# Stores, roots and GpSimd work moved at the end of an attention layer that feeds a soft mixture of experts

**Trace summary.** The page is one execution under the profiler, slowest core; times in us unless marked ns, Lnnn a source line. Parts: engine busy times, 40 slices in busy tenths (PEclk is TensorE's granted clock), DMA queues, the critical chain, the costliest instruction groups (busy, mean ns, idle before and its releaser), DMA issues.

```text
span 827.2 us, 16651 instructions
## 1 busy us (share of the span) xinstructions
PE 795.5 (96%) x5162; PEld 692.0 (84%) x5162; DVE 688.1 (83%) x1343; ACT 646.0 (78%) x1300; POOL 195.5 (24%) x242
## 2 busy tenths in 40 slices
PE   8988888789999999999999999999999999999997
PEld 7757666577788888887988999999999999999997
DVE  8777889589999889989857888888898888587776
ACT  5866778586787787878669898888888888777775
POOL 0242111032233224532511413132222222000000
PEclk9999999999999999999999999999999999999999
DMA  9332230111222352223300202020302030266883
GB/s 291 135 102 78 77 101 26 52 52 65 96 96 90 127 193 100 90 78 126 117 1 15 89 2 102 0 101 0 101 0 101 0 101 0 101 225 209 282 291 114
DMA packets 55300, 81.23 MB, mean 98 GB/s; under 512 B 3408, under 2 KB 34000, under 8 KB 55120
## 3 DMA queue, kind: packets, MB, share of 16 engines
q1 hardware_dynamic: 55248, 80.59, 28.9%
HBM read 55.41 MB, written 25.17 MB: 97 GB/s over the span
## 4 chain that ended last, share of the span: by engine, by line
PE 74%; DVE 3%; ACT 1%; issue 1%; DVEq 0%; ACTq 0%
PE bank L1219 22%; PE bank L1263 16%; PE bank L1328 11%; PE bank L1105 9%; PE bank L1080 9%; PE bank L1211 3%; PE bank L1089 3%; PE bank L1070 1%; DVE run_min L2401 1%; PE bank L1125 0%; DVE neg_lt L2387 0%; PE bank L1115 0%; DVE disp_r L2421 0%; DVE comb L2410 0%; ACT squared L1994 0%
## 5 line engine op out<-in xcount | busy, mean ns | idle before, releaser
L1219 PEld LDWEIGHTS bank<-w_r,act_r 128*128 128x128 f32 x1536 | 199.3, 190 | 11.3 <-issue 1.0
L1219 PE MATMUL bank<-w_r,act_r 128*128 128x256 f32 x1536 | 202.7, 282 | 0.0
L1105 PE MATMUL bank<-disp_r,y_r 128*128 128x512 f32 x384 | 103.2, 405 | 1.0 <-DVE disp_r L2421 1.0
L1080 PE MATMUL bank<-yT_r,snT 128*128 128x512 f32 x384 | 100.7, 398 | 0.1
L2636 DVE TENSOR_TENSOR act_r<-act,act_r 128x512 fp32r<-128x512 f32 x112 | 83.7, 753 | 18.5 <-ACT act_r L1822 18.2
L1328 PE MATMUL bank<-eo_r,comb_r 128*128 128x258 f32 x768 | 92.1, 282 | 0.0
L1328 PEld LDWEIGHTS bank<-eo_r,comb_r 128*128 128x128 f32 x768 | 92.0, 189 | 0.0
L1263 PE MATMUL bank<-snT,w_op 128*128 128x512 f32 x336 | 87.7, 395 | 0.2 <-DVE act L2630 0.2
L1080 PEld LDWEIGHTS bank<-yT_r,snT 128*128 128x128 f32 x384 | 71.9, 189 | 18.3 <-issue 2.3
L1105 PEld LDWEIGHTS bank<-disp_r,y_r 128*128 128x128 f32 x384 | 67.7, 189 | 13.4 <-DVE disp_r L2421 1.4
L1822 ACT ACTIVATE act_r<-act 128x512 fp32r<-128x512 f32 x112 | 71.0, 634 | 10.1
(11 more groups left out here) (239 smaller groups left out, 1637.5 us busy)
## 6 DMA issues: line engine op xcount, KB each, us to landing
combine_scratch<-comb SPq DMA_DIRECT2D x64, 256.0 KB, 2.0
stage<-in_w SPq DMA_DIRECT2D x16, 1024.0 KB, 5.3
stage<-combine_scratch SPq DMA_DIRECT2D x4, 2048.0 KB, 9.1
snT<-combine_scratch SPq DMA_DIRECT2D x4, 2048.0 KB, 9.3
slots_eo<-in_x_t SPq DMA_DIRECT2D x8, 512.0 KB, 5.9
x_scratch<-stage SPq DMA_DIRECT2D x8, 512.0 KB, 4.6
x<-x_scratch SPq DMA_DIRECT2D x8, 512.0 KB, 4.0
x_d<-x_scratch SPq DMA_DIRECT2D x8, 512.0 KB, 9.6
```

The source lines that it names most:

```text
L1080: last = pe.matmul(bank[m % 2][:, :], snT[:, i, k, m * S:(m + 1) * S], yT_r[:, j, k, :], start=(n == 0), stop=(n == len(steps) - 1))
L1105: last = pe.matmul(bank[4 + k][:, :], y_r[:, i, t, k * P:(k + 1) * P], disp_r[h][:, j, t, :], start=(n == 0), stop=(n == len(fill_steps) - 1))
L1219: done = pe.matmul(bank[BH + 2 * f + c // 2][:, (c % 2) * D:(c % 2 + 1) * D], act_r[:, tile, a, c * S:(c + 1) * S], w2_r[:, w, j, :], star ...
```

**Timings so far.**

- median of 3 runs (lowest to highest): 827.84 us (827.05 to 830.64)
- the profiled execution: time, span: 829.05 us, 827.2 us
- TensorE matmul, weight load busy: 795.5 us (96%), 692.0 us (84%)
- VectorE busy: 688.1 us (83%)
- ScalarE busy: 646.0 us (78%)
- GpSimd busy: 195.5 us (24%)
- TensorE busy in the stretches 90 to 120, 120 to 150, 150 to 180 us: 25.89, 25.61, 24.49 us of 30

**Reference program.**

```python
# attention, per batch: 16 heads of 16; dots are divided by their row's length, there is no softmax
dots = einsum('bhid,bhjd->bhij', q, k)
norm = sqrt(sum(dots * dots, axis=-1))
attn = dots / maximum(norm, 1e-12) * norm_g + norm_b
out  = einsum('bhij,bhjd->bhid', attn, v)         # then w_out and b_out
x2 = x + layernorm(attention(layernorm(x)))

# soft mixture: 8 experts of 128 slots
xn = rmsnorm(layernorm(x2), norm_gamma)
sn = rmsnorm(slot_embeds, slot_norm_gamma)
logits   = einsum('bnd,esd->bnes', xn, sn)
dispatch = softmax(logits, axis=1)                # over the tokens
combine  = softmax(logits over all slots)         # over the slots
slots = einsum('bnd,bnes->besd', xn, dispatch)
eo    = gelu(slots @ w1 + b1) @ w2 + b2
out   = x2 + layernorm(combine @ eo)
```

**Change tried.** Six moves, none of which changes what is computed:

- In the loop over batches the store of x2 is queued ahead of the load of a later x, and after the loop the store of batch B-3 is queued ahead of the wait for y and the load that follows it.
- VectorE writes the last quarter of x2 ahead of the scaling of o, no longer between the two low parts of oT.
- The slots are multiplied by the two gammas on GpSimd, once; ScalarE then only rounds them, and GpSimd, not VectorE, makes their low part.
- In the last attention stage ScalarE keeps the second qT ahead of rounding oT.
- In the stretch behind it ScalarE does every square and root of batches B-2 and B-1 (but for the last layernorm) ahead of the first exponential; VectorE writes x2 of batch B-2 earlier and makes y of batch 1 and the first inverses later.
- In the same stretch TensorE issues the projection ahead of the first two dispatch transposes.

```diff
--- before.py
+++ after.py
@@ -611,20 +611,19 @@
                     b = 2 * it + u
                     sp.wait_ge(x_loaded, 16 * (b - 1))
                     alone(sp)
-                    sp.wait_ge(x2_ready, (b - 3) * NT)
+                    store_x2(b - 4)
                     load_x(b)
-                    store_x2(b - 4)
                     load_xT(b, u)
             def load_x2(b):
                 sp.dma_start(x2[:], x2_v[:, ds(b * NT, NT), :]).then_inc(x2_loaded, 16)
 
             sp.wait_ge(x2_stored, 16 * (B - 4))
             load_x2(0)
-            store_x2(B - 4)
+            for b in (B - 4, B - 3):
+                store_x2(b)
             sp.wait_ge(y_ready, 1)
             load_x2(1)
-            for b in (B - 3, B - 2):
-                store_x2(b)
+            store_x2(B - 2)
             attention_finished(sp)
             sp.wait_ge(x2_stored, 16 * (B - 1))
 
@@ -753,6 +752,14 @@
                     nc.gpsimd.tensor_tensor(part, part, scale_row.rearrange("p (s e) -> p e s", e=E)[:, h * EH:(h + 1) * EH],
                                             ALU.mult).then_inc(se_step, 1)
 
+            def apply_gamma(h):
+                for k in range(KD):
+                    pool.wait_ge(se_step, 5 + h * KD + k)
+                    alone(pool)
+                    cols = slice(h * EH * S, (h + 1) * EH * S)
+                    nc.gpsimd.tensor_scalar(seT[:, k, cols], seT[:, k, cols], both_gam[:, k:k + 1], 1.0,
+                                            ALU.mult, ALU.mult).then_inc(se_step, 1)
+
             keep_stats(2)
             rest_of_xT(2)
             for b in range(3, B):
@@ -763,6 +770,18 @@
                     pool.wait_ge(se_loaded, 64)
                     for h in range(HALVES):
                         scale_slots(h)
+                    for h in range(HALVES):
+                        apply_gamma(h)
+
+            def rest_of_slots(h):
+                for k in range(KD):
+                    pool.wait_ge(snT_hi, h * KD + k + 1)
+                    cols = slice(h * EH * S, (h + 1) * EH * S)
+                    nc.gpsimd.tensor_tensor(snT[:, 1, k, cols], seT[:, k, cols], snT[:, 0, k, cols].bitcast(F32),
+                                            ALU.subtract).then_inc(snT_ready, 1)
+
+            for h in range(HALVES):
+                rest_of_slots(h)
 
             def normalise_dispatch(b, m):
 
@@ -1154,11 +1173,11 @@
                 for h in range(KD):
                     spread_norms(b, h)
                 logits(0, 4, True)
+                logits(0, 5, True)
+                projection(b)
                 transpose_dispatch(0, 0, True)
-                logits(0, 5, True)
+                logits(0, 6, True)
                 transpose_dispatch(0, 1, True)
-                projection(b)
-                logits(0, 6, True)
                 transpose_dispatch(0, 2, True)
                 logits(0, 7, True)
                 transpose_dispatch(0, 3, True)
@@ -1365,9 +1384,9 @@
 
             def round_slots(h):
                 for k in range(KD):
-                    sc.wait_ge(se_step, 5 + h * KD + k)
+                    sc.wait_ge(se_step, 9 + h * KD + k)
                     cols = slice(h * EH * S, (h + 1) * EH * S)
-                    act_fn(snT[:, 0, k, cols], seT[:, k, cols], ACT.Copy, scale=both_gam[:, k:k + 1])\
+                    act_fn(snT[:, 0, k, cols], seT[:, k, cols], ACT.Copy)\
                         .then_inc(snT_hi, 1)
 
             def root_first():
@@ -1592,10 +1611,11 @@
                 if end and back:
                     square_x2(b - 2, 1, 2)
                 if back:
+                    if before_y:
+                        keep_qT(b, 1, False)
                     for h in range(KD):
                         round_oT(b - 1, first_back, not odd, it, h)
                 if before_y:
-                    keep_qT(b, 1, False)
                     round_yT(0, first=True, at=0)
                 if following and back:
                     round_xn(b + 1)
@@ -1693,28 +1713,23 @@
             def last_back_and_first_weights():
 
                 b = B - 1
-                square_proj(b - 1, begin=0, end=2)
-                exp_dispatch(0, 0, True)
+                square_proj(b - 1)
+                root_proj(b - 1)
                 for h in range(KD):
                     keep_o(b, h, False)
                 keep_norms(b)
-                exp_dispatch(0, 1, True)
-                square_proj(b - 1, begin=2, end=NT)
+                square_x2(b - 1, 0, NT)
                 for h in range(KD):
                     root_norm(b, h)
-                root_proj(b - 1)
-                exp_dispatch(0, 2, True)
+                root_x2(B // 2, B - 1)
                 for h in range(KD):
                     round_oT(b, False, True, 0, h)
-                for m in range(3, E):
+                for m in range(E):
                     exp_dispatch(0, m, True)
-                    if m in (3, 4):
-                        square_x2(b - 1, 2 * (m - 3), 2 * (m - 2))
                     if m >= 3:
                         round_dispatch(0, m - 3, True)
                     if m in (4, 5):
                         round_y(0, m - 4, True)
-                root_x2(B // 2, B - 1)
                 round_yT(1, first=True)
                 round_dispatch(0, E - 3, True)
 
@@ -2026,14 +2041,6 @@
                 dve.wait_ge(se_step, 3)
                 v.reciprocal(se_scale[:], se_scale[:]).then_inc(se_step, 1)
 
-            def rest_of_slots(h):
-                for k in range(KD):
-                    dve.wait_ge(snT_hi, h * KD + k + 1)
-                    cols = slice(h * EH * S, (h + 1) * EH * S)
-                    v.scalar_tensor_tensor(out=snT[:, 1, k, cols], in0=seT[:, k, cols],
-                                           scalar=both_gam[:, k:k + 1], in1=snT[:, 0, k, cols].bitcast(F32),
-                                           op0=ALU.mult, op1=ALU.subtract).then_inc(snT_ready, 1)
-
             def rest_of_wqkv(part):
                 cols = slice(D, 3 * D) if part else slice(0, D)
                 dve.wait_ge(wqkv_hi, part + 1)
@@ -2288,16 +2295,14 @@
                     add_proj(b - 2, 1, 2)
                 if following and back:
                     norm_x(b + 1, 0, NT // 2)
-                if before_y:
-                    rest_of_slots(0)
                 if end:
                     add_proj(b - 2, 2, 3)
                 if odd:
                     keep_sums(b, it)
                 if following and back:
                     norm_x(b + 1, NT // 2, NT)
-                if before_y:
-                    rest_of_slots(1)
+                if end:
+                    add_proj(b - 2, 3, NT)
                 if back:
                     scale_o(b - 1, 0)
                 if following and not back:
@@ -2313,11 +2318,8 @@
                     norm_x(b + 1, NT // 2, NT)
                 if back:
                     scale_o(b - 1, 1)
-                    rest_of_oT(b - 1, not odd, 0)
-                if end:
-                    add_proj(b - 2, 3, NT)
-                if back:
-                    rest_of_oT(b - 1, not odd, 1)
+                    for h in range(KD):
+                        rest_of_oT(b - 1, not odd, h)
                 if front and not back:
                     rest_of_second()
                     dve.wait_ge(consts_loaded, 16 * N_CONSTS)
@@ -2439,19 +2441,20 @@
                 keep_proj(b - 1, False)
                 keep_logits(0, 0, True)
                 times_q(b)
-                invert_sum(0, 0)
+                add_proj(b - 1, 0, 2)
                 keep_logits(0, 1, True)
-                make_y(1, False)
+                add_proj(b - 1, 2, NT)
                 clamp_norm(b)
                 invert_norm(b)
                 keep_logits(0, 2, True)
-                invert_sum(0, 1)
                 for h in range(KD):
                     scale_o(b, h)
                 keep_logits(0, 3, True)
                 for h in range(KD):
                     rest_of_oT(b, True, h)
-                add_proj(b - 1)
+                make_y(1, False)
+                invert_sum(0, 0)
+                invert_sum(0, 1)
                 keep_logits(0, 4, True)
                 invert_sum(0, 2)
                 fold_min(0, 1, True)
```

**Forecast.** During attention TensorE works nearly all the time, so its idle gaps were taken to count: 9.8 - 1.9 + 3.85 - 1.28 = 10.5 us, taken as 9.3 us, giving 818.5 us, range 813.5 to 825.

**Effect.** Run time went down by 1.7%.

| | before | after |
|---|---|---|
| median (lowest to highest) | 828.58 us (827.05 to 830.64) | 814.44 us (813.76 to 815.86) |
| ratio, 95% interval | | 0.983 (0.9803 to 0.9857) |
| span of the profiled execution | 827.2 us | 813.1 us |
| start of TensorE's first product into the slots | 180.25 us | 167.26 us |

The change makes the kernel 14.1 us faster. 13.0 us of that are there by the first product of dispatch and y (180.25 - 167.26) and 14.5 us by the spreading of the shifts in batch 1 (192.27 - 177.73); 14.2 us are left at the same product of the last batch (381.33 - 367.16), and from there on both kernels take the same time.

A forecast was written before the change was run, and what follows sets the result against it.

The forecast's parts named there:

- The five gaps close, 9.8 us: TensorE's five idle gaps ahead of the product of heads and queries were to close, saving 9.8 us.
- The early quarter costs 1.9 us back at gk: In the loop, the 0.48 us quarter of x2 was to delay scaling and gk's low part, costing about 1.9 us.
- At attention's end gk, qT and the table load give 1.03 + 1.54 + 1.28 = 3.85 us: Last batch: freeing gk, freeing y's transposes, and moving the table load from ahead of the norms save 3.85 us together.
- The late exponentials give 1.28 us back: Behind the projection, later exponentials make ScalarE's row longer than TensorE's work; one table load, 1.28 us, was deducted.
- GpSimd frees VectorE, nothing comes back: Last batch: the slots' low part leaves VectorE, freeing gk, 1.03 us; the sum deducted nothing for GpSimd's work.
- the haircut of 1.2 us: Summed gain of 10.5 us taken as 9.3 us, since other short chains lie close behind those removed.

**Why the prediction was right in direction and in its main mechanism, and short by a third in size.**

The forecast was 818.5 us (813.5 to 825), 9.3 us less than 827.84; measured were 814.44 us, 14.1 us less than the 828.58 us of the runs beside it.

**The main cause** is the store of x2. Before, `proj` was blocked until a store had landed that was queued behind a load of x and began only after the last quarter of x2, late in the batch. VectorE waited 2.65 to 3.21 us for it in each of five batches, and TensorE stood idle ahead of the product of heads and queries for 9.8 us in five gaps. With the store ahead of the load and the quarter ahead of the scaling, and nothing else changed, all five gaps closed and the kernel took 819.96 us beside 828.24: 8.3 us, the larger part of the gain. The queue order alone gave 6.8 us (821.41). It left 2.3 us of these gaps, because VectorE still waited 0.54 to 1.97 us for the store, and it opened 2.6 us of new ones (1.05, 0.85 and 0.73), because the displaced load of x came late, by 1.07 to 1.40 us; with the early quarter as well, which lets both transfers start sooner, neither was left. The early quarter alone was not run. It might close the same gaps by itself, so the share of each of the two moves is open; that the two together are the main cause is shown.

Step by step, against what had been forecast:

- *The five gaps close, 9.8 us.* Right: none is left.
- *The early quarter costs 1.9 us back at gk.* This is the step that was mis-sized. gk is an operand of attention that VectorE completes. The gaps ahead of it in the loop had been 0.34 us each; two of them grew, to 0.54 and 0.62 us, about 0.5 us in all. The forecast took 0.48 us from each batch as if VectorE's row were full; but just ahead of the scaling VectorE stood idle, waiting for TensorE, and that idle time took in most of the quarter. In three batches in a row it was 0.32, 0.57 and 0.31 us before and is 0, 0.17 and 0 us now, and the gaps at gk became 0.54, 0.34 and 0.62 us: the quarter came through only where the idle time was shorter than its 0.48 us.
- *At attention's end gk, qT and the table load give 1.03 + 1.54 + 1.28 = 3.85 us.* Nearly right: the three gaps gave 0.69 + 1.54 + 1.24 = 3.5 us. With qT put back behind the rounding the 1.53 us gap returned, so that order alone was its cause. With the old order of the whole stretch behind attention put back the 1.69 us gap returned. The Trainium skill, "ScalarE: Activation LUTs", section "What ACT_TABLE_LOAD costs", puts a switch at 2.66 us, 1283 ns of load and 1380 ns of drain. The load took 1.28 us here, and the next ACTIVATE started 0.02 us behind it (162.81 + 1.28, then 164.11). The next load started 0.03 us behind the ACTIVATE ahead of it (165.34 + 0.28, then 165.65). 1.24 us came back, so in this kernel the measurement decides for the load alone.
- *The late exponentials give 1.28 us back.* Wrong: they cost nothing measurable. The two gaps behind the projection were 1.23 and 0.73 us before and are 1.09 and 0.73 us now. Instead the new order also took away a gap of 1.19 us ahead of the spreading of shifts in batch 1, which the forecast didn't count. The old order of that stretch, put back on all three engines, cost 2.8 us (817.26 against 814.44), and both gaps returned, 1.69 and 1.17 us.
- *GpSimd frees VectorE, nothing comes back.* This was the blind spot. Two new gaps of 2.17 and 1.33 us arose. GpSimd's scaling of the slots takes 6 us in both kernels, from 57 to 63 us. Before, VectorE's 3.20 us wait for the store, which ended at 57.42 us, held back its later work, so that a piece of the residual and the low part of the Gram matrix came at 64.01 and 64.41 us, behind GpSimd. With that wait gone they come at 60.40 and 62.15 us, beside GpSimd, and stretched from 0.48 to 1.83 and from 0.68 to 2.00 us. With the queue order alone changed, where 1.85 us of that wait were left, the gap was 0.98 us. With GpSimd's operations made narrow they fell back to 0.48 and 0.69 us, the 2.17 us gap went, and the first product into the slots came 3.2 us earlier. The first gap isn't due to the new multiplication by the gammas: with only the store and the quarter changed the same 2.17 us gap was there. The second gap belongs to GpSimd's new subtractions, beside which two small operations of VectorE took 0.92 and 1.20 us instead of 0.17 us each; with the slots back on VectorE that gap went and the ones of the kernel before came back (2.35 against 1.67 us idle in the stage), so the move took 0.69 us from gk, nearly what was forecast, and 0.90 us from a gap ahead of it, and paid 1.33 us for them.
- *The clock.* Not in the forecast. Before, the product of heads and queries took 3.02 and 2.95 us right after the gaps of 2.32 and 1.96 us, and 1.95 us elsewhere; the granted clock was 0.70 from 60 to 65 us and 0.54 from 155 to 157 us, so it was partly at 1.2 GHz. After, the second of these dips is gone (1.00 from 155 to 160 us), and the first has its like behind the new 2.17 us gap (0.66 from 65 to 70 us). Summed over the matmuls that took longer than the same ones elsewhere, an estimate is 3.3 us before and 1.7 us after, 1.6 us gained.

The sum from the traces: TensorE's gaps of the kernel before between 36 and 215 us come to 21.9 us and those of the kernel after to 9.2 us, 12.7 us less; with 1.6 us of clock that is 14.3 us, beside 14.1 us measured. The two deductions that weren't due, 1.9 and 1.3 us less the 0.5 us paid, and the haircut of 1.2 us explain 3.9 us of the 4.8 us that the forecast was short. The rest is a balance: 1.2 us of the shifts, 1.6 us of clock and about 2 us of other small gaps came on top, GpSimd took 3.5 us, and attention's end gave 0.4 us less than forecast. That what was left out on either side came so close to cancelling is luck: none of it was weighed.

**What to carry to other kernels.**

When an engine waits for a buffer that a store still reads, look first at what stands ahead of the store in its queue, and at how late its last piece is written: reordering both cost no work here and gave more than all other moves together. A wait keeps things apart: before removing one, look at which work of another engine the operations behind it will slide beside, because they may not keep their durations there. Don't deduct in full the time of an operation that is moved forward: part of it goes into the time that its engine stood idle just behind the new place.

**What the runs showed of the hardware.**

GpSimd slows VectorE in a way that depends on the operation: beside GpSimd's 128x512 operations on SBUF, VectorE's operations with both inputs in SBUF took up to 2.00 us instead of 0.69 us, and one of 16 columns took 0.92 instead of 0.17 us, while the product of a PSUM bank with qT kept its 0.69 us. GpSimd lost less: its four operations took 6.35 instead of 5.96 us. The Trainium skill, "SBUF — State Buffer", section "Who interferes with whom", says that a VectorE instruction with two SBUF inputs contends with a GpSimd instruction that reads SBUF, and that the contention is an exclusive lock. The trace agrees for these operations: the 1.35 and 1.31 us that the two wide ones took longer are less than one GpSimd operation, of which four took 6.35 us, and the narrow one took 0.75 us longer. An operation of 16 columns with a single tensor as input was lengthened as well, from 0.17 to 1.20 us beside GpSimd's subtractions; why is left open here.

A dip of the granted clock costs beyond the gap in front of it, and not the same in every execution: behind the same gap of some 2.2 us, 65 to 70 us was granted 0.66 in the changed kernel and 0.50 with qT put back, which moved all that follows by 1.6 us before any edit of that kernel had taken effect.
